# Attention over 4096 tokens: one of two f32 products of each chunk split into three f32r products, with new orders on the other engines

## The diff under test

The even tile of each pair is split: ScalarE copies each chunk of its exponentials to an f32r tile (the high half), GpSimd subtracts that from the f32 values (the low half), and h of the even tile is split in the same way (ScalarE and GpSimd). TensorE makes the even tile's product of a chunk as three f32r products; the odd tile's stays one f32 product. ScalarE scales h for both tiles, VectorE only inverts the sums. Chunk 0 of all pairs is summed in a PSUM bank of its own and moved once at the end; the other seven chunks go round three banks. The halves have four slots. ScalarE's order is fixed: one exponential after the high half of chunk 4 of a pair, the other after that of chunk 0 of the next. In the last layer two semaphores become one.

```diff
-        h_scaled = mem.sb("h_scaled", [P, RING, C])
+        h_scaled = mem.sb("h_scaled", [P, H_RING, C])
+        h_high = mem.sb("h_high", [P, H_RING, C], F32R)
+        h_low = mem.sb("h_low", [P, H_RING, C], F32R)
+        h_even = mem.sb("h_even", [P, C])
+        exps_high = mem.sb("exps_high", [P, HALVES, CHUNK], F32R)
+        exps_low = mem.sb("exps_low", [P, HALVES, CHUNK], F32R)
...
+        def moved(pair, c):
+
+            return pair * MOVED + c - 1
+
+        def sum_bank(pair, c):
+            return value_ps[BANKS if c == 0 else moved(pair, c) % BANKS][:, :]
...
             def values(pair):
 
-                pe.wait_ge(exp_ready, GROUP * (pair + 1))
-
-                pe.wait_ge(h_scaled_ready, GROUP * (pair + 1))
+                pe.wait_ge(h_low_step, 2 * pair + 2)
                 for c in range(CHUNKS):
-                    i = pair * CHUNKS + c
-
-                    pe.wait_ge(value_added, i + 1)
-                    for k in range(GROUP):
-                        slot = (GROUP * pair + k) % RING
-                        mm = pe.matmul(value_ps[i % 4][:, :], h_scaled[:, slot, :],
-                                       exps[:, slot, c * CHUNK:(c + 1) * CHUNK], start=(k == 0), stop=(k == GROUP - 1))
-                    mm.then_inc(value_made, 1)
+                    i, s = pair * CHUNKS + c, (pair * CHUNKS + c) % HALVES
+                    if c > 0 and moved(pair, c) >= BANKS:
+
+                        pe.wait_ge(value_added, moved(pair, c) - BANKS + 1)
+                    out, first, last = sum_bank(pair, c), c > 0 or pair == 0, c > 0 or pair == PAIRS - 1
+
+                    pe.wait_ge(exps_low_ready, i + 1)
+                    split_product(pe, out, (h_high[:, pair % H_RING, :], h_low[:, pair % H_RING, :]), (exps_high[:, s, :], exps_low[:, s, :]),
+                                  first, False)
+                    if c == 0:
+
+                        pe.wait_ge(exp_ready, GROUP * (pair + 1))
+
+                        pe.wait_ge(h_scaled_ready, GROUP * (pair + 1))
+                    pe.matmul(out, h_scaled[:, pair % H_RING, :], exps[:, (GROUP * pair + 1) % RING, c * CHUNK:(c + 1) * CHUNK],
+                              start=False, stop=last).then_inc(value_made, 1)
                     yield
...
-            for t in range(TILES):
+            def exponentials(t):
...
                 act.wait_ge(neg_ready, t + 1)
                 act.activation(exps[:, slot, :], exps[:, slot, :], ACT.Exp, bias=neg_max[:, slot:slot + 1],
                                accum_out=total[:, slot:slot + 1]).then_inc(exp_ready, 1)
 
+            def high_halves(first, end):
+                for i in range(first, min(end, PAIRS * CHUNKS)):
+                    pair, c = divmod(i, CHUNKS)
+                    t = GROUP * pair
+
+                    act.wait_ge(exp_ready, t + 1)
+                    if i >= HALVES:
+
+                        act.wait_ge(value_made, i - HALVES + 1)
+                    act.activation(exps_high[:, i % HALVES, :], exps[:, t % RING, c * CHUNK:(c + 1) * CHUNK], ACT.Copy).then_inc(exps_high_ready, 1)
+
+            def scale_h(t):
+                if t >= TILES:
+                    return
+                pair, odd = divmod(t, GROUP)
+
+                act.wait_ge(inverse_ready, t + 1)
+                out = (h_scaled if odd else h_high)[:, pair % H_RING, :]
+                act.activation(out, h_tok[:, t, :], ACT.Copy, scale=inverse[:, t % RING:t % RING + 1]).then_inc(h_scaled_ready, 1)
+
+            for t in range(GROUP):
+                for g in range(t * QUARTERS, (t + 1) * QUARTERS):
+
+                    act.wait_ge(h_made, g + 1)
+                    act.activation(h_tok[:, 4 * g:4 * g + 4, :].rearrange("p t c -> p (t c)"), value_ps[g % 4][:, :], ACT.Copy).then_inc(h_copied, 1)
+                exponentials(t)
+                if t == 0:
+                    high_halves(0, HALVES)
+
+            act.wait_ge(h_copied, CHUNKS)
+            for k in range(GROUP):
+                scale_h(k)
+            for pair in range(PAIRS):
+                i, t = CHUNKS * pair + HALVES, GROUP * (pair + 1)
+                high_halves(i, i + 1)
+                exponentials(t)
+                high_halves(i + 1, i + 4)
+                scale_h(t)
+                high_halves(i + 4, i + 5)
+                exponentials(t + 1)
+                high_halves(i + 5, i + 6)
+                scale_h(t + 1)
+                high_halves(i + 6, i + 8)
+
+        @block.gpsimd
+        def _(pool):
+            for pair in range(PAIRS):
+                t, s = GROUP * pair, pair % H_RING
+
+                pool.wait_ge(h_scaled_ready, t + 1)
+                pool.tensor_tensor(h_even[:, :], h_tok[:, t, :], inverse[:, t % RING:t % RING + 1].to_broadcast([P, C]), ALU.mult).then_inc(h_low_step, 1)
+
+                pool.wait_ge(h_low_step, 2 * pair + 1)
+                pool.tensor_tensor(h_low[:, s, :], h_even[:, :], h_high[:, s, :].bitcast(F32), ALU.subtract).then_inc(h_low_step, 1)
+                for c in range(CHUNKS):
+                    i = CHUNKS * pair + c
+
+                    pool.wait_ge(exps_high_ready, i + 1)
+                    pool.tensor_tensor(exps_low[:, i % HALVES, :], exps[:, t % RING, c * CHUNK:(c + 1) * CHUNK],
+                                       exps_high[:, i % HALVES, :].bitcast(F32), ALU.subtract).then_inc(exps_low_ready, 1)
+
...
-            def scale_h(t):
+            def invert_total(t):
                 slot = t % RING
...
-                dve.wait_ge(inverse_ready, t + 1)
-                dve.tensor_scalar(h_scaled[:, slot, :], h_tok[:, t, :], inverse[:, slot:slot + 1], None,
-                                  ALU.mult).then_inc(h_scaled_ready, 1)
-
             def add_chunk(pair, c):
-                i = pair * CHUNKS + c
+                if c == 0 and pair < PAIRS - 1:
+                    return
                 out = value[:, c * CHUNK:(c + 1) * CHUNK]
 
-                dve.wait_ge(value_made, i + 1)
-                if pair == 0:
-                    dve.tensor_copy(out, value_ps[i % 4][:, :]).then_inc(value_added, 1)
+                dve.wait_ge(value_made, pair * CHUNKS + c + 1)
+                if pair == 0 or c == 0:
+                    dve.tensor_copy(out, sum_bank(pair, c)).then_inc(value_added, 1)
                 else:
 
-                    dve.wait_ge(value_added, i - CHUNKS + 5)
-                    dve.tensor_tensor(out, out, value_ps[i % 4][:, :], ALU.add).then_inc(value_added, 1)
...
-                    if c in (5, 7) and pair + 1 < PAIRS:
-                        scale_h(GROUP * (pair + 1) + (c - 5) // 2)
+                    if c in (3, 6) and pair + 1 < PAIRS:
+                        invert_total(GROUP * (pair + 1) + c // 6)
```

More of the change, by code:

```diff
@@ L96, in column_softmax_attention @@
     PAIRS = TILES // GROUP
+    HALVES = 4
+    MOVED = CHUNKS - 1
+    BANKS = 3
+    H_RING = 3
     LOADS = [(0, 1), (1, 2), (2, 4), (4, CHUNKS)]
@@ L136, in column_softmax_attention @@
         inverse_ready = mem.sem("inverse_ready")
-        h_scaled_ready = mem.sem("h_scaled_ready")
+        h_scaled_ready, h_low_step = mem.sem("h_scaled_ready"), mem.sem("h_low_step")
+        exps_high_ready, exps_low_ready = mem.sem("exps_high_ready"), mem.sem("exps_low_ready")
         value_made = mem.sem("value_made")
@@ L210, in turn_out @@
             def turn_out(g):
-                pe.wait_ge(value_added, (PAIRS - 1) * CHUNKS + g + 5)
+                pe.wait_ge(value_added, (PAIRS - 1) * MOVED + g + 1)
                 pe.wait_ge(out_step, g + 1)
@@ L292, in _ @@
                 round_parts(g)
-            for t in range(TILES):
+            def exponentials(t):
+                if t >= TILES:
+                    return
                 slot = t % RING
-                for g in range(t * QUARTERS, min((t + 1) * QUARTERS, CHUNKS)):
-                    act.wait_ge(h_made, g + 1)
-                    act.activation(h_tok[:, 4 * g:4 * g + 4, :].rearrange("p t c -> p (t c)"), value_ps[g % 4][:, :], ACT.Copy).then_inc(h_copied, 1)
                 act.wait_ge(neg_ready, t + 1)
@@ L308, in _ @@
             dve.sem_inc(score_copied, 2)
-            dve.sem_inc(value_added, 4)
             dve.wait_ge(fg_in, 32)
@@ L331, in scale_h @@
                 dve.reciprocal(inverse[:, slot:slot + 1], total[:, slot:slot + 1]).then_inc(inverse_ready, 1)
-                dve.wait_ge(inverse_ready, t + 1)
-                dve.tensor_scalar(h_scaled[:, slot, :], h_tok[:, t, :], inverse[:, slot:slot + 1], None,
-                                  ALU.mult).then_inc(h_scaled_ready, 1)
             def add_chunk(pair, c):
-                i = pair * CHUNKS + c
+                if c == 0 and pair < PAIRS - 1:
+                    return
                 out = value[:, c * CHUNK:(c + 1) * CHUNK]
-                dve.wait_ge(value_made, i + 1)
-                if pair == 0:
-                    dve.tensor_copy(out, value_ps[i % 4][:, :]).then_inc(value_added, 1)
-                else:
```

(27 more changed lines are left out.)

## What the kernel has to compute

```python
xf = x.reshape(b, n, c)                                  # n = 4096, c = 128
f = jnp.einsum('bnc,cd->bnd', xf, kernel_f[0, 0])        # d = 16
g = jnp.einsum('bnc,cd->bnd', xf, kernel_g[0, 0])
hh = jnp.einsum('bnc,cd->bnd', xf, kernel_h[0, 0])
s = jnp.einsum('bnd,bmd->bnm', g, f)
beta = jax.nn.softmax(s, axis=1)
v = jnp.einsum('bnm,bmc->bnc', beta, hh)
return gamma * v.reshape(b, h, w, c) + x
```

## Where the time went without the edit

| what | value |
|---|---|
| time, median of 3 (lowest to highest) | 1053.16 us (1050.72 to 1132.64) |
| the profiled execution: time, span of the slowest core | 1051.5 us, 1049.7 us |
| busy in the span: PE, DVE, ACT, POOL | 89%, 64%, 39%, 12% |
| busy from 100 to 200 us: PE, DVE, ACT, POOL | 100.00, 89.58, 44.02, 0.00 us |
| granted clock of TensorE from 100 to 300 us | 1.00 |
| VectorE: eviction of a quarter, addition of a chunk, scaling of h (mean of one) | 1219, 686, 287 ns |
| ScalarE: exponential of a tile; of 128x512 in the second attention | 3711 ns; 599 ns |

### Profiler output for the unedited kernel

One profiled execution on the slowest core, in us unless ns is written; L12 is line 12 of the kernel. 1 busy time (PEld: TensorE's weight loads), 2 busy tenths in 40 slices (PEclk: granted clock), 3 DMA queues, 4 the chain that ended last, 5 costly groups with the idle time before them and its releaser, 6 DMA issues. The chain is left out here.

```text
span 1049.7 us, 13031 instructions; the slowest of 8 cores (1040.6 to 1049.7 us)
## 1 busy us (share of the span) xinstructions
PE 935.7 (89%) x4841; PEld 606.7 (58%) x4854; DVE 671.7 (64%) x1334; ACT 407.6 (39%) x655; POOL 124.8 (12%) x113
## 2 busy tenths in 40 slices
PE   5889999999998799999956588749899999996997
PEld 3534444443444488888835377739877777662444
DVE  2578989898885774444475577666274234568675
ACT  3444444444442522222217254534422223221684
POOL 0000000000000220000002286504154000000000
PEclk9889999999999799999987899879999999998899
DMA  5000000000000000000034222240000000000000
GB/s 108 1 1 0 1 0 1 0 1 1 0 1 27 1 1 1 1 1 1 0 89 117 82 64 79 64 113 1 1 1 1 1 1 0 1 1 1 11 11 21
DMA packets 39007, 21.11 MB, mean 20 GB/s; under 512 B 3104, under 2 KB 38560, under 8 KB 38944
## 3 DMA queue, kind: packets, MB, share of 16 engines
q1 hardware_dynamic: 32940, 17.40, 6.4%
q10 hardware_dynamic: 6004, 2.87, 1.0%
HBM read 15.01 MB, written 5.24 MB: 19 GB/s over the span
## 5 line engine op out<-in xcount | busy, mean ns | idle before, releaser
L301 ACT ACTIVATE l_exps<-l_exps,l_neg_max 128x4096 f32<-128x4096 f32 x32 | 118.7, 3711 | 146.3 <-DVE l_neg_max L324 146.3
L319 DVE TENSOR_SCALAR_CACHE_REDUCE l_exps<-l_score 128x1024 f32<-128x1024 f32 x128 | 151.5, 1219 | 7.1 <-PE l_score L178 7.0
L194 PE MATMUL l_value<-l_exps,l_h_scaled 128*128 128x512 f32 x256 | 121.1, 616 | 3.1 <-issue 3.1
L194 PE MATMUL l_work<-l_exps,l_h_scaled 128*128 128x512 f32 x256 | 118.4, 604 | 0.0
L606 ACT ACTIVATE l_exps<-l_energy 128x512 f32<-128x512 f32 x64 | 38.3, 599 | 121.9 <-PE l_energy L73 121.9
L194 PEld LDWEIGHTS l_value<-l_exps,l_h_scaled 128*128 128x128 f32 x256 | 46.9, 194 | 61.8 <-issue 61.1
L194 PEld LDWEIGHTS l_work<-l_exps,l_h_scaled 128*128 128x128 f32 x256 | 46.0, 189 | 56.6 <-issue 56.6
L683 DVE CAST l_exps_high<-l_exps 128x512 fp32r<-128x512 f32 x64 | 30.1, 471 | 74.2 <-ACT l_exps L606 74.2
L71 PE MATMUL l_work<-l_ahead_conv_high,l_ahead_w_low 128*128 128x512 f32 x144 | 67.0, 466 | 0.0
L73 PE MATMUL l_work<-l_ahead_conv_high,l_ahead_w_high 128*128 128x512 f32 x144 | 57.7, 400 | 0.0
L72 PE MATMUL l_work<-l_ahead_conv_low,l_ahead_w_high 128*128 128x512 f32 x144 | 57.6, 400 | 0.0
(11 more groups left out here) (254 smaller groups left out, 1805.2 us busy)
## 6 DMA issues: line engine op xcount, KB each, us to landing
l2a_v_tile<-l_v SPq DMA_DIRECT2D x76, 49.0 KB
l2a_v_tile<-l_v ACTq DMA_DIRECT2D x52, 49.0 KB
l_y<-whole_tok_b SPq DMA_DIRECT2D x8, 256.0 KB, 3.4
whole_tok_a<-l_y SPq DMA_DIRECT2D x4, 512.0 KB, 6.4
l_v<-l2a_n_tok SPq DMA_DIRECT2D x8, 256.0 KB, 2.6
l2b_w_stage<-in_l_w SPq DMA_DIRECT2D x1, 1152.0 KB, 9.4
whole_tok_a<-in_x SPq DMA_DIRECT2D x2, 512.0 KB, 9.3
out<-whole_tok_b SPq DMA_DIRECT2D x4, 256.0 KB, 2.3
```

Of the source, the lines that this page charges most:

```text
L194: mm = pe.matmul(value_ps[i % 4][:, :], h_scaled[:, slot, :], exps[:, slot, c * CHUNK:(c + 1) * CHUNK], start=(k == 0), stop=(k == GROUP - 1))
L301: act.activation(exps[:, slot, :], exps[:, slot, :], ACT.Exp, bias=neg_max[:, slot:slot + 1], accum_out=total[:, slot:slot + 1]).then_inc( ...
L319: dve.tensor_scalar(exps[:, slot, q * QUARTER:(q + 1) * QUARTER], score_ps[i % 2][:, :], 1.0, None, ALU.mult, ALU.max, accum_out=quarter_m ...
```

## Timing with the edit

The edit saved 1.3% of the run time.

The median of all five executions went from 1057.48 to 1039.91 us. The ratio of the two kernels is 0.9874, with a 95% interval of 0.9829 to 0.9918; of the 1053.16 us on record before, that is about 13 us less. The profiled execution took 1043.5 us. In some executions of either kernel part of the cores ran TensorE at a granted clock of some 0.81, between its two levels (in the experiments pairs of cores, through most of the second attention, at a loss of some 21 us), so the ratio is taken without such executions, and the experiments are read stage by stage, their times from cores and executions without that loss.

What follows compares the result with a forecast made beforehand. TensorE was taken to bound the first attention's steady stretch; 23 us saved there, less 4 us of stalls and 3 us at the start, left 16 us off 1053: 1037 us, range 1028 to 1051.

Steps and rivals of the forecast that it cites:

- the other engines fit: First attention, steady stretch: VectorE, ScalarE (about 13 us) and GpSimd (10.5 to 12.5 us plus two small subtractions) fit TensorE's 15.8 us pair.
- The saving of 23 us: First attention: three f32r products at 0.68 us replace one f32 product at 0.86, saving 0.18 us on each of 128 chunks.
- The 4 us of stalls: First attention: allowance of 4 us in all for TensorE stalls, because the chain to the sixth chunk is tight.
- The chain of evictions, exponential, high half and low half: First attention: work needed before a pair's sixth chunk, estimated at 15.5 to 16.3 us from that chunk back to itself.
- The 3 us at the start: Start of first attention: 3 us lost, as four high halves precede the second exponential and h's split passes through GpSimd.
- The strongest way to the other side: First attention: GpSimd subtractions stretch to 2.1 us competing with VectorE, a pair takes about 17.8 us, the kernel 1063 us.

## Looking back

### Why the prediction was right

The prediction was 1037 us, a gain of 16 from 1053, as 23 us of saved TensorE time less 7 us of stalls and of a longer start; 1039.91 us was measured, a gain of about 13, inside the range of 1028 to 1051. The mechanism was right. That the number came so close is luck in part: its terms came out at 18.4 us and not at 16, and a loss that it did not have took some back.

- **The main cause.** The time fell because TensorE, which never idles in the steady stretch of the first attention, makes the even tile's product of a chunk as three f32r products in 0.70 us instead of one f32 product in 0.86. Two chunks with their scores take 3.98 us instead of 4.30, and the first attention takes 316.6 instead of 333.9 us in the mean of eight cores. With both products in f32 again, but ScalarE still scaling h and chunk 0 still in a bank of its own, the two chunks took 4.29 us again and the stage 334.6 us: without the split the rest of the change is worth no time.
- **The bank of its own for chunk 0 is not needed.** With chunk 0 added by VectorE in every pair again, VectorE was busy 93% and two chunks still took 3.98 us, the stage 315.7 us. The prediction's step that the other engines fit held. What the scaling of h on ScalarE is worth beside the split was not run; given back, it would bring VectorE to some 97% (an estimate: two scalings of 0.29 us in the 15.9 us of a pair more).
- **The saving of 23 us** was a little too large: it took 0.68 us for the three f32r products, from start to start, from the second attention, where f32r products follow each other. Between f32 products it is 0.70, so a chunk saves 0.16 and not 0.18 us: 128 × 0.16 = 20.5 us.
- **The 4 us of stalls did not come.** The chain of evictions, exponential, high half and low half was thought as long as TensorE's pair. In the trace TensorE has no idle time in the steady stretch, and two chunks take 3.98 us each time; the low half of a pair's sixth chunk was ready at 183.34 us and TensorE turned to it at 184.25.
- **The 3 us at the start** measured 2.1 in the mean of eight cores: from VectorE's last reduction before the first value product to that product 3.41 us passed instead of 1.31 (on core 0 3.58 instead of 1.30).
- **The strongest way to the other side, GpSimd slowed to 2.1 us a subtraction by VectorE,** did not happen: a subtraction took 1286 ns, beside VectorE's evictions of 1219 ns, as long as before.
- **What the sum lacked** lies behind the first attention, where the sum had nothing. 20.5 − 2.1 = 18.4 us compares with 17.3 measured for that stage (the 1.1 us between them is left open), but the spans of the cores fell by 13.3 only in the mean. In the second attention, whose code did not change, two of eight cores had a VectorE cast of 9.7 and 10.4 us instead of 0.43, held while GpSimd made eight clearing writes; TensorE idled some 6.6 us and then, on the slowest core, ran some 5 us at a granted clock of 0.52. These cores took 217.4 and 219.2 us there, the others 209.0 to 211.9, and the time is that of the slowest core. With the writes spread out, no cast was over 1.68 us and all cores took 209.0 to 210.5 us; with the writes spread out in both kernels the mean span fell by 19.0 us, from 1046.4 to 1027.4, and the time from 1053.56 and 1049.40 to 1035.11 us. In these few executions without the hold the gain in time was about the 16 us of the prediction. Whether the change itself makes the hold likelier is open: it also showed, at 4.4 us, on one core of the kernel with the split taken out. In the other executions of the changed kernel no trace tells what the slowest core lost.

The last layer's 1.6 us more can't be put down to the change: the kernel before took 290.0 us there in its own profiled execution and 291.4 with the writes spread out in the second attention, the changed kernel 291.6.

### What to carry to other kernels

Where TensorE never waits, its own instruction time is the currency: an f32 product split in three f32r products paid here (0.70 for 0.86 us), as ScalarE and GpSimd had the room to make the halves, and freeing VectorE, busy 90%, paid nothing by itself. Take the price of such a group from its own surroundings: here three f32r products took 0.70 us beside an f32 product and 0.68 among others of their kind. And when one stage gains and the kernel gains less, compare the stages core by core: the slowest core may have lost it in code that nobody touched.

### What was not expected of the hardware

A VectorE cast from SBUF to SBUF, 0.43 us alone, took 10.43 us beside eight GpSimd writes of 1.41 us that ran back to back (10.85 us), and 4.3 to 4.4 us on three cores of two other kernels; on the other cores of the kernels without pacing it came in between two writes (the longest cast of a core was 1.0 to 1.8 us). The Trainium skill, page "SBUF — State Buffer", section "Who interferes with whom", says that a VectorE instruction in a two-port mode, as a cast can be, contends with GpSimd for one pair of ports, that whichever issues first has it for its whole instruction, and that the other is fully blocked. That a cast waits agrees with the trace, though no run here shows the mode of this cast. A wait for one write would be some 1.4 us, and the trace shows the cast passed over for all the writes that were left.
